# Per-graph expert products as two 64-column halves, with expert weights fetched per group

### Which function is being tuned?

```python
x = x + L0_gnn(layernorm(x), adj, nodemask, ...)     # attention-like graph block
x = x + L0_ffn(layernorm(x), ...)                    # 8 experts, two for each node
x = x + L1_gnn(layernorm(x), adj, W1, b1, W2, b2, W3, b3)   # three layers: adj @ (x @ W) + b, relu between
n = layernorm(x)                                     # (128, 64, 256)
scores = softmax(mean(n, axis=1) @ Wg + bg)          # one decision for each graph, 16 experts
idx = argmax(scores); gate = scores[idx]
x = x + gate * (n @ We[idx] + be[idx])               # We[idx] is 256 x 256, one for each graph
```

### What was edited?

The copy of the transposed rows is dense (`n3T`, two slots), and each expert product takes the 64 columns of one graph and writes the 64 output rows of that graph; the two graphs of a tile alternate. SyncE reads the chosen expert numbers of each group and fetches eight matrices of 256 KB into a two-slot buffer. The products and the final sums of a group are done one pass later, and the orders of the engines' passes differ.

```diff
-        n3z = c(GT * KD * 2 * P, "p (j k g n) -> p j k g n", j=GT, k=KD, g=2)
+        n3T = c(2 * GT * KD * P, "p (s j k n) -> p s j k n", s=2, j=GT, k=KD)
         we_at = c.at
-        we_sb = c(E1 * KD * D)
+        we_sb = c(2 * GT * 2 * KD * D, "p (s j b k n) -> p s j b k n", s=2, j=GT, b=2, k=KD)
...
+            def load_we(g):
+                sp.wait_ge(expert_ready, g.n + 1)
+                sp.sem_inc(sp_held, 1)
+                wait(sp, out_mm, 2 * (g.n - 1))
+                sp.sem_inc(sp_held, 1)
+                for j in range(GT):
+                    for b in range(2):
+                        e = sp.value_load(expert[b * NODES:b * NODES + 1, g.slot, j:j + 1], min_val=0, max_val=E1 - 1)
+                        sp.dma_start(we_sb[:, g.slot, j, b], we[ds(e, 1), :, :].rearrange("e (k p) n -> p (e k) n", p=P)
+                                     ).then_inc(we_in[g.slot], 16)
+
+            def stage_c(nxt2, nxt, prev, prev2):
                 def body(h, par):
                     if nxt:
                         load_adj_c(At(h, par, 1))
+                    if prev:
+                        load_we(At(h, par, -1))
+                    if prev2:
+                        store_out(At(h, par, -2))
                     if nxt2:
                         load_c(At(h, par, 2))
-                    if prev:
-                        store_out(At(h, par, -1))
                 return body
 
-            straight(0, 1, stage_c(True, False, False))
...
                     if nxt2:
                         gather_y(At(h, par, 2))
+                    if nxt:
+                        norm2(At(h, par, 1))
                     if prev:
                         gather_be(At(h, par, -1))
-                    if nxt:
-                        norm2(At(h, par, 1))
                     if cur:
...
             def copy_n3T(g, pair):
 
                 act.wait_ge(n3T_mm, 2 * g.n + pair + 1)
-                wait(act, out_mm, 2 * (g.n - 1) + pair + 1)
-                wait(act, m_done, g.n)
-                for b in range(2):
-                    ins = act.activation(
-                        n3z[:, 2 * pair:2 * pair + 2, :, b, b * NODES:(b + 1) * NODES],
-                        bank[4 + pair].rearrange("p (j k n) -> p j k n", j=2, k=KD)
-                        [:, :, :, b * NODES:(b + 1) * NODES], ACT.Copy)
-                ins.then_inc(n3z_ready, 1)
+                wait(act, out_mm, 2 * (g.n - 2) + pair + 1)
+                wait(act, m_done, g.n - 1)
+                act.activation(n3T[:, g.slot, 2 * pair:2 * pair + 2].rearrange("p j k n -> p (j k n)"),
+                               bank[4 + pair][:, :], ACT.Copy).then_inc(n3T_ready, 1)
...
             def graph_expert(g, pair):
 
-                pe.wait_ge(expert_ready, g.n + 1)
+                pe.wait_ge(we_in[g.slot], 16 * 2 * GT * (g.used + 1))
+                pe.wait_ge(n3T_ready, 2 * g.n + pair + 1)
                 wait(pe, ysum_done, 2 * (g.n - 1) + pair + 1)
-                pe.sem_inc(pe_held, 1)
                 for j in range(2):
-                    for b in range(2):
-                        e = pe.value_load(expert[b * NODES:b * NODES + 1, g.slot, 2 * pair + j:2 * pair + j + 1],
-                                          min_val=0, max_val=E1 - 1)
-                        for k in range(KD):
-                            mm = pe.matmul(bank[6 + pair][:, j * D:(j + 1) * D], n3z[:, 2 * pair + j, k, b],
-                                           we_sb[:, ds(e * (KD * D) + k * D, D)],
-                                           start=(b == 0 and k == 0), stop=(b == 1 and k == KD - 1))
+                    for k in range(KD):
+                        for b in range(2):
+                            rows = slice(b * NODES, (b + 1) * NODES)
+                            mm = pe.matmul(bank[6 + pair][rows, j * D:(j + 1) * D],
+                                           n3T[:, g.slot, 2 * pair + j, k, rows], we_sb[:, g.slot, 2 * pair + j, b, k],
+                                           start=(k == 0), stop=(k == KD - 1))
                 mm.then_inc(out_mm, 1)
 
-            def stage_c(cur, prev):
+            def stage_c(cur, prev, prev2):
                 def body(h, par):
-                    g, gp = At(h, par), At(h, par, -1)
+                    g, gp, gpp = (At(h, par, d) for d in (0, -1, -2))
                     if cur:
                         times_adj(g, 0)
                         times_w(g, 0)
@@ -1228,24 +1225,26 @@
                         times_w(g, 1)
                     if prev:
                         graph_logits(gp)
+                    if prev2:
+                        graph_expert(gpp, 0)
                     if cur:
                         times_adj(g, 2)
                         times_w(g, 2, (0,))
                     if prev:
                         spread_gate(gp)
+                    if prev2:
+                        graph_expert(gpp, 1)
                     if cur:
                         times_w(g, 2, (1,))
-                    if prev:
-                        graph_expert(gp, 0)
-                        graph_expert(gp, 1)
...
-            def stage_c(nxt, cur, prev):
+            def stage_c(nxt, cur, prev, prev2):
                 def body(h, par):
-                    g1, g, gp = (At(h, par, d) for d in (1, 0, -1))
+                    g1, g, gp, gpp = (At(h, par, d) for d in (1, 0, -1, -2))
                     if cur:
                         add_bias(g, 0)
                     if nxt:
                         add_x2(g1, 0)
                     if prev:
                         graph_sum(gp)
+                    if nxt:
+                        add_x2(g1, 1)
                     if cur:
                         add_bias(g, 1)
+                    if nxt:
+                        stats_x2(g1)
                     if prev:
                         graph_gate(gp)
-                    if nxt:
-                        add_x2(g1, 1)
+                    if cur:
+                        add_bias(g, 2)
                     if prev:
                         take_gate(gp)
-                    elif nxt:
-                        stats_x2(g1)
-                    if cur:
-                        add_bias(g, 2)
-                    if nxt and prev:
-                        stats_x2(g1)
+                    if prev2:
+                        finish(gpp)
                     if cur:
                         add_x3(g)
                         stats_x3(g)
-                    if prev:
-                        finish(gp)
```

More of the change, by code:

```diff
@@ L343, in program @@
         ys_out = [sem(f"ys_out{s}") for s in range(2)]
-        we_in = sem("we_in")
-        n3z_zeroed = sem("n3z_zeroed")
+        we_in = [sem(f"we_in{s}") for s in range(2)]
         x2_in = [sem(f"x2_in{s}") for s in range(2)]
@@ L370, in program @@
         n3T_mm = sem("n3T_mm")
-        n3z_ready = sem("n3z_ready")
+        n3T_ready = sem("n3T_ready")
         m_done = sem("m_done")
@@ L523, in _ @@
                 load_adj_c(At(0, par))
[L525 to L536, removed]
+            looped(sp, FI + 5, ITEMS - 1, stage_f)
             straight(ITEMS - 1, ITEMS, stage_f)
@@ L544, in store_out @@
                 sp.dma_start(tokens4(out, g.n), outc).then_inc(out_out, 16)
-            def stage_c(nxt2, nxt, prev):
+            def load_we(g):
[9 more added lines that the diff above has]
+            def stage_c(nxt2, nxt, prev, prev2):
                 def body(h, par):
@@ L549, in body @@
                         load_adj_c(At(h, par, 1))
+                    if prev:
+                        load_we(At(h, par, -1))
+                    if prev2:
+                        store_out(At(h, par, -2))
                     if nxt2:
                         load_c(At(h, par, 2))
-                    if prev:
-                        store_out(At(h, par, -1))
-                return body
-            straight(0, 1, stage_c(True, False, False))
[L557 to L560, removed]
+                return body
+            straight(0, 1, stage_c(True, False, False, False))
+            straight(1, 2, stage_c(True, True, True, False))
+            straight(2, 4, stage_c(True, True, True, True))
+            looped(sp, 4, GROUPS - 2, stage_c(True, True, True, True))
+            straight(GROUPS - 2, GROUPS - 1, stage_c(False, True, True, True))
+            straight(GROUPS - 1, GROUPS + 1, stage_c(False, False, True, True))
+            straight(GROUPS + 1, GROUPS + 2, stage_c(False, False, False, True))
             sp.wait_ge(out_out, 16 * GROUPS)
@@ L742, in _ @@
             pool.wait_ge(w_ready, LOADS)
-            pool.memset(n3z.rearrange("p j k g n -> p (j k g n)"), 0.0).then_inc(n3z_zeroed, 1)
             pool.wait_ge(y_placed, 1)
@@ L958, in stage_c @@
                 return body
-            act.wait_ge(n3z_zeroed, 1)
+            act.wait_ge(w_ready, LOADS)
             straight(0, 1, stage_c(True, True, False))
@@ L1181, in n3_transposes @@
```

(33 more changed lines are left out.)

### What did one profiled run look like?

One profiled execution on the slowest core, in us unless ns is written; L12 is line 12 of the kernel. 1 busy time (PEld: TensorE's weight loads), 2 busy tenths in 40 slices (PEclk: granted clock), 3 DMA queues, 4 the chain that ended last, 5 costly groups with the idle time before them and its releaser, 6 DMA issues.

```text
span 1463.1 us, 28080 instructions
## 1 busy us (share of the span) xinstructions
PE 1323.7 (90%) x7186; PEld 1072.3 (73%) x7187; DVE 788.9 (54%) x2158; ACT 526.0 (36%) x1113; POOL 631.5 (43%) x777
## 2 busy tenths in 40 slices
PE   6998986298789996999999999995899999999996
PEld 4565553187678885888888988884777777777784
DVE  2678767256744442444444444443666666666663
ACT  3566543243123231232323232322443443443441
POOL 2552368716653386033203320015555655655522
PEclk9999998599899998999999999997999999999998
DMA  9375455526564567564324431112343333443312
GB/s 294 111 224 158 148 175 182 182 88 200 164 189 165 159 207 216 166 191 147 97 97 140 140 97 53 55 60 76 87 112 86 104 114 85 107 109 85 108 33 58
DMA packets 151090, 192.79 MB, mean 132 GB/s; under 512 B 31361, under 2 KB 124289, under 8 KB 151041
## 3 DMA queue, kind: packets, MB, share of 16 engines
q0 software_dynamic: 41728, 100.69, 23.9%
q1 hardware_dynamic: 109312, 91.53, 20.4%
HBM read 129.64 MB, written 62.52 MB: 131 GB/s over the span
## 4 chain that ended last, share of the span: by engine, by line
PE 50%; POOL 4%; issue 3%; DVE 2%; ACT 2%; DMA 1%; DVEq 0%; ACTq 0%; POOLq 0%; SPq 0%
PE bank L1085 24%; PE bank L1175 10%; PE bank L1213 5%; PE bank L1161 5%; PE bank L1109 3%; POOL work L718 2%; PE bank L1077 1%; POOL work L709 1%; ACT work L886 1%; PE bank L1185 1%; ACT xg L911 1%; DVE work L1717 1%; POOL rstd L579 1%; DMA work<-xs_dram 0%; DVE work L1615 0%
## 5 line engine op out<-in xcount | busy, mean ns | idle before, releaser
L850 ACT ACTIVATE hsT_hi<-bank 128x512 fp32r<-128x512 f32 x135 | 80.8, 598 | 381.5 <-PE bank L1109 381.5
L1640 DVE TENSOR_TENSOR work<-bank,work 128x512 f32<-128x512 f32 x135 | 93.4, 692 | 181.7 <-PE bank L1085 92.0
L1085 PE MATMUL bank<-w_hi,xsT_hi 128*128 x540 | 182.8, 420 | 0.0
L1175 PE MATMUL bank<-gw_sb,work 128*128 128x256 f32 x768 | 180.7, 385 | 0.9 <-ACT work L906 0.9
L1085 PE MATMUL bank<-w_lo,xsT_hi 128*128 x540 | 171.5, 399 | 0.0
L1085 PE MATMUL bank<-w_hi,xsT_lo 128*128 x540 | 169.2, 395 | 0.0
L630 POOL DMA_DIRECT2D w_hi<-in_w x48 | 35.5, 753 | 301.0 <-PE bank L1085 299.3
L1175 PEld LDWEIGHTS bank<-gw_sb,work 128*128 128x128 f32 x768 | 141.3, 190 | 19.2 <-ACT work L906 1.1
L709 POOL DMA_INDIRECT work<-ys_dram,slot_now x128 | 125.8, 983 | 47.8 <-issue 34.1
L606 POOL DMA_INDIRECT xs_dram<-xg,slot_now x128 | 126.0, 984 | 38.9 <-issue 33.5
L1213 PE MATMUL bank<-work 128*128 x512 | 138.5, 405 | 4.2 <-issue 2.9
(11 more groups left out here) (186 smaller groups left out, 2336.6 us busy)
## 6 DMA issues: line engine op xcount, KB each, us to landing
work<-in_w POOLq DMA_DIRECT2D x48, 512.0 KB, 4.7
w_hi<-in_w POOLq DMA_DIRECT2D x48, 512.0 KB, 5.3
work<-xs_dram SPq DMA_DIRECT2D x135, 128.0 KB, 2.1
ys_dram<-work SPq DMA_DIRECT2D x135, 128.0 KB, 1.7
work<-in_x SPq DMA_DIRECT2D x16, 512.0 KB, 5.3
x_dram<-work SPq DMA_DIRECT2D x16, 512.0 KB, 3.1
n_dram<-work SPq DMA_DIRECT2D x16, 512.0 KB, 4.0
xg<-n_dram POOLq DMA_DIRECT2D x16, 512.0 KB, 4.5
```

Source lines behind the costliest of these rows:

```text
L1085: mm = pe.matmul(to, a[:, k * P:(k + 1) * P], w[:, ds(w_columns + k * n, n)], start=(a is hi and w is w_hi and k == 0), stop=(a is lo and ...
L1175: mm = pe.matmul(bank[2 + pair][:, j * D:(j + 1) * D], hT[:, 2 * pair + j, k], gw_sb[:, layer, k], start=(k == 0), stop=(k == KD - 1))
L1640: dve.tensor_tensor(h_sb[:, i.slot], bank[4 + i.slot][:, :], g_sb[:, i.slot], ALU.mult).then_inc(h_done, 1)
```

### How long did it take before?

| what | value |
|---|---|
| median of 3 runs | 1467.93 us (1462.27 to 1469.23) |
| profiled execution, its own time | 1464.79 us |
| span of that execution in the trace | 1463.1 us |
| busy over the span: PE, DVE, ACT, POOL | 90%, 54%, 36%, 43% |
| stretch 1200 to 1300 us (last stage): PE busy, DVE, ACT, POOL | 97.69, 67.03, 37.89, 55.74 us |
| same stretch: granted clock of PE, DMA share, GB/s | 1.00, 0.38, 93 |
| chain of waits, 1100 to 1150 us: PE L1175, L1213, L1161 | 39.2%, 33.9%, 16.3% |
| one group, DVE: two L1779 (products plus bias row) | 1.29 us |
| one group, DVE: four L1257, gap, four L1263 (statistics) | 1.41 + 0.19 + 0.38 us |
| one group, POOL: the four instructions of `rsqrt` (from 1161.44 to 1163.33) | 1.9 us |
| two passes in a row, first PE L1161 starts at | 1138.36 and 1165.68 |
| `x_dram` load of 512 KB, issue to landing | 4.3 us |

### What did the forecast say?

TensorE set the pace before; afterwards the loop through the normalised rows would, at 31 us a pass against 27.3. 1464 + 15 x 3.7 + 10 = 1530 us, with some lateness of the loads 1538 us, range 1500 to 1585.

### Faster or slower?

Slower: a run takes 9.1% more time than it did.

The changed kernel takes 1600.06 us in the median (1592.26 to 1601.14, 4 runs) against 1465.1 us: a ratio of 1.0909, with a 95% interval of 1.0859 to 1.0959. It is slower by some 135 us, more than the forecast 1538 us and above the forecast range.

What follows compares the result with a forecast made beforehand.

Steps and rivals of the forecast that it cites:

- the side: Whole kernel: slower by over 0.5% at 0.87, within 0.5% at 0.05, faster by over 0.5% at 0.08.
- The products themselves: Last stage, TensorE: sixteen matrix products take about 7 us one after the other, 3.5 us in pairs, against 8.7 us.
- worth nothing: Last stage: the 8.7 us of products stood behind the last layer product and covered the way to the next normalised rows.
- The wait before the transposes: Last stage: transposes can start about 14 us after the last layer product; TensorE gets to them after 5.5 us.
- this loop: Last-stage pass: 14 + 13.4 + 3.5 = 31 us with halves overlapping, 34.5 us without, against 27.3 us.
- The step that failed most: Weight fetch, x1 load behind it on the same queue: lands near 15 us into the next pass, about when VectorE arrives.
- The ends of the stage: End of the kernel: the weight fetch, which begins only after the gate, adds some 10 us.

Runs made afterwards that it cites:

- the shorter way: Changed kernel with x1 load on ScalarE's queue, both products behind the logits, final sums before the bias, gather_be behind the rsqrt; 1491.48 us, pass 27.58 us.

### Why was the prediction right about the side and too small about the size?

The main cause of the measured slowdown is that the change took the expert products away from the end of each pass, where they had covered other engines' work, and set two other things in their place. The normalised rows for the transposes now take 14.1 us from the last layer product, where TensorE is ready for them after 5.4, and the load of x1 (the next group's input rows) stands in a queue behind eight weight fetches. With nothing moved but the x1 load to ScalarE's queue the kernel took 1545.12 us, so 55 of the 135 us are the x1 load's place behind the fetches. The other 80 us are the order of work with the slower clock that follows its idle time, and not the fetched bytes: with the fetch left out from the third group on the kernel took 1546.65 us, with the same 32.55 us in each of the last 11 passes. When the order was shortened as well, it took 1491.48 us: of the 78 us over the kernel before, each beside its own, 31 were left.

- **The products themselves were forecast rightly.** The prediction took 3.5 us a group if the column halves work side by side and 7 us if not. The trace has 3.9 us for the sixteen matrix products of a group, 0.24 us each, where a product over the full width takes 0.44 us. Its records show the two halves in pairs that start 0.01 us apart, with 0.22 us from pair to pair, which before was the distance of single records of full width. The Trainium skill's page "TensorE: Matmul & The Clock Gate", Part 3 (Packing small matmuls), says that small matmuls on different tiles of the array run at once; the trace agrees for two halves in fp32, by these 0.01 us.
- **That they were worth nothing was the right reading.** In the kernel before TensorE looked like the only limit, 97.69 of 100 us busy. But its 8.7 us of products lay beside a way of the same length over VectorE, GpSimd and ScalarE to the next group's normalised x2, for which it waited 0.26 us. With the column halves alone, in the old order and with fixed experts, the kernel was 2% slower (1.0146 to 1.0252), not faster.
- **The wait before the transposes was forecast rightly, the last microsecond by luck.** The prediction named the way: bias, gate, final sums, four gathers, rsqrt and norm_x3, with add_x3 and the statistics beside the gathers. The terms that follow one another add up to 13.0 us (0.7 + 0.4 + 1.29 + 1.67 + 4 x 1.25 + 1.9 + 2.06), and it wrote "about 14" without saying what the last one is. The trace shows 14.1 us, with 8.7 us of TensorE idle before the transposes; the missing 1.1 us are the stops between the engines, the longest 0.8 us between the final sums and the first gather. With the final sums ahead of the bias, the rsqrt ahead of the gathers and both products of a group behind the logits, besides the moved x1 load, that way was 8.3 us, TensorE stood at most 2.9 us before the transposes, and a pass fell from 32.5 to 27.58 us.
- **The clock was missing from the sum.** The prediction had 31 us for this loop, and the kernels in which x1 doesn't limit (on its own queue, or without the fetch) have 32.4 to 32.5. It took all durations at the full clock and gave no reason for that. The changed kernel's windows show what follows the idle time:

```profile
1268.30:1271.80 3.50, 3.43 (x16) 2.67 (x15) 3.33 (x7) 0.55 (x1) 0.78 (x1) 1.00 0.45 141
1271.80:1280.40 8.60, 0.00 (x0) 0.00 (x0) 2.84 (x10) 2.18 (x5) 6.08 (x10) 0.72 0.84 191
1280.40:1282.30 1.90, 1.88 (x9) 1.89 (x10) 0.00 (x0) 0.98 (x3) 1.29 (x3) 0.50 0.98 339
1282.30:1285.60 3.30, 3.30 (x18) 3.30 (x17) 0.00 (x0) 1.63 (x4) 2.69 (x3) 0.50 1.11 378
```

  The columns are the stretch, its length, busy time of PE, PEld, DVE, ACT and POOL, then the granted clock. It is 1.00 before the idle time and 0.50 after, which is 1.2 GHz in place of 2.4; the transposes take 1.96 us for 1.04, the products with adj behind them 3.62 us for 2.15. In the run without the fetch the granted clock was 0.50 over the transposes (1.96 us) and 0.76 over the products with adj, and those took 2.47 us. There the loop does set the pace, and by these rows the lower clock costs it 1.2 us a pass (0.9 and 0.3), 18 us in 15 passes. The Trainium skill's page "TensorE: Matmul & The Clock Gate", Part 1 (The HAM clock gate), describes a clock with these two levels, of which the lower belongs to an engine that has been idle; this trace agrees.
- **The step that failed most was the x1 load.** The prediction had the load of the next group's rows, behind the weight fetches on SyncE's queue, land "near 15 us into the next pass, about when VectorE gets there", and left 8 us in all for late loads. In the trace VectorE is there at 8.9 us and has the data at 20.9 us. The forecast had not priced the fetches' issue on SyncE: a register load and a fetch take 1.33 us, eight of them 10.7 us, and only then come the store and the x1 load, which then needs 7.8 us for 512 KB where it took 4.3 us. It is not the whole wait of 12 us that counts. Up to about 18 us a late x1 costs little, since the sum behind it on VectorE waits for the transposed rows anyway, until 17.2 us in the run without the fetch. Without the register loads x1 came at 18.6 us, with an eighth of the bytes at 17.9 us, and the passes lasted 32.94 and 33.10 us, near the 32.41 us without the fetch. The last 2 to 3 us, from 18 to 20.9, bring the pass to 35.68 us. Against x1 on its own queue that is 3.2 us a pass, 48 us in 15 passes, where the prediction had 8 us in all.
- **The ends of the stage** were forecast at 10 us, and 135 us less 15 x 8.36 us leaves 10 us. That this agrees shows nothing: worked out in the same way the remainder is near 0 us for the kernel with only the x1 load moved (78 us less 15 x 5.18) and 27 us for the one with the shorter way (31 us less 15 x 0.26). What the ends cost in all stays open. One part stands in the trace: the last group's weights are fetched with no other work left, and TensorE waits 15.2 us for them (from 1571.8 to 1587.05 us), 16.3 us in the kernel with the shorter way.

Together: 27.3 us before, 31 us forecast with the wait before the transposes, 1.4 us mostly for the clock, 3.2 us for x1, makes 35.6 us, and the trace has 35.68. Besides the 1.2 us of the clock, the products account for 0.4 us (3.9 for 3.5). These shares are read from rows of single passes; no run isolates the clock.

### What carries over to other kernels?

An engine that is busy 98% of the time can have a second path of the same length beside it: before an operation of 8.7 us is shortened or moved, look at what the other engines do meanwhile and how short the waits are that follow it; a wait of 0.26 us that ends on another engine is the sign. Work that is moved from the end of a loop's pass uncovers what the other engines do there: here TensorE stood for 8.7 us while the final sums and the gathers lay in that way, and for at most 2.9 us once they were moved out of it. A load that the next pass needs early should not stand behind a burst of fetches on its queue; its place alone was worth 55 us here, with fetches that take their addresses from registers.

### What did the runs show of the hardware that was not expected?

- A fetch of 256 KB whose address comes from a register costs SyncE 1.33 us, of which the register load is most: the eight spread over 9.85 us with register loads and 3.96 us without, and 9.44 us with an eighth of the bytes.
- Two megabytes of weights a group, moved while x1 is loaded from another queue, cost no time that can be seen: 32.55 us a pass with them and without, over the last 11 passes. In a pass of 27 us they no longer come free: there TensorE waited for the weights in ten products, 17.7 us in all. With x1 on the same queue they held it up: VectorE had it 12.6 us after its issue when it was issued soon behind them, and 5.4 us after its issue from ScalarE's queue.
- Idle time of TensorE cost more than itself. With the column halves alone, after 5.19 us of idle, the granted clock was 0.50, and sixteen records took 3.78 us in place of 1.98 us; the pass, which gained nothing from the halves, became 1.9 us longer. In the changed kernel, after 8.69 us of idle, the transposes took 1.96 us. With the shorter way, where the waits before the transposes were at most 2.9 us, they took 1.09 us in the pass shown, at a granted clock of 1.00.
